# Batch 0's x tiles ahead of its context tiles, scales spread by a matmul, sums of batch 1 in other banks, and stores of batch 0 held, in a fused attention and expert kernel

## The edit

- The four scale and zero-point scalars are loaded as single numbers and spread over the 128 partitions by a product with ones into PSUM bank 7; before, four loads each wrote 128 partitions.
- SP loads the four x tiles of batch 0 first, then its context tiles. The work of quantizing and of moving transposed tiles is shared out anew among ACT, DVE and POOL, and each program is reordered to match.
- The row and column sums of batch 1 go to banks 5 and 4 (before 0 and 1), so they wait for other readers, and the PE order of both batches' products changes. All products of batch 1 now stand ahead of the first expert product.
- The stores of batch 0 wait until the eight raw slots hold the first weights of the third pair.

The diff, cut to its core:

```diff
-CTX_ORDER = {"act": [1, 2, 4, 6, 8, 9, 11, 15, 14],
-             "dve": [7],
-             "pool": [0, 3, 5, 10, 13, 12]}
+CTX_ORDER = {"act": [5, 8, 10, 11, 15, 14],
+             "dve": [2, 4],
+             "pool": [0, 1, 3, 6, 7, 9, 12, 13]}
 Q1_ORDER = {"act": [0, 1, 3, 4],
-            "dve": [2, 6],
-            "pool": [5, 7]}
-Q1T_ORDER = {"act": [0, 4, 5],
-             "dve": [1, 2, 3, 6, 7]}
+            "dve": [2, 7],
+            "pool": [5, 6]}
+Q1T_ORDER = {"act": [0, 1, 2, 5, 4, 7],
+             "dve": [3, 6]}
 H_ORDER = {"act": [],
            "dve": [],
            "pool": [0, 1, 2, 3]}
...
-Q1T_BANK = [4, 5, 4, 5, 4, 5, 4, 4]
+Q1T_BANK = [4, 5, 4, 5, 2, 3, 4, 4]
+CONST_BANK = 7
 GATE_BANK = 6
 ATT_BANK = [[0, 2, 4, 6], [2, 6, 0, 2]]
-COL_BANK = [6, 1]
-ROW_BANK = [7, 0]
+COL_BANK = [6, 4]
+ROW_BANK = [7, 5]
...
+            if b == 0:
+                for slot in range(RAW):
+                    eng.wait_ge(raw_in[slot], 16 * (2 + 2 * TOP_K + 1))
...
             load_x(1)
+            load_x(2)
+            load_x(3)
             load_ctx(0)
             load_ctx(1)
-            load_x(2)
-            load_x(3)
-            for c in range(2, KT):
-                load_ctx(c)
+            load_ctx(2)
+            load_ctx(3)
+            load_ctx(4)
+            load_ctx(5)
+            load_ctx(6)
+            load_ctx(7)
             load_x(4)
             load_x(5)
             load_ctx(8)
             load_ctx(9)
             load_x(6)
             load_x(7)
-            for c in range(10, CTXN):
-                load_ctx(c)
+            load_ctx(10)
+            load_ctx(11)
+            load_ctx(12)
+            load_ctx(13)
+            load_ctx(14)
+            load_ctx(15)
...
             with nc.allow_non_contiguous_dma(reason="small operands"):
-                for i, a in enumerate((s1, z1)):
-                    act.dma_start(qp[:, i:i + 1], a.to_broadcast([P, 1])).then_inc(scales1_in, 16)
-                for i, a in enumerate((s2, z2)):
-                    act.dma_start(qp[:, 2 + i:3 + i], a.to_broadcast([P, 1])).then_inc(scales2_in, 16)
-                act.dma_start(small[:, 0:NE], gate_w[D:D + 1, :]).then_inc(small_in, 16)
-                act.dma_start(small[:, NE:2 * NE], gate_b.rearrange("(a e) -> a e", a=1)
+                for i, a in enumerate((s1, z1, s2, z2)):
+                    act.dma_start(small[:, i:i + 1], a.rearrange("(a e) -> a e", a=1)).then_inc(scales_in, 16)
+                act.dma_start(small[:, 4:4 + NE], gate_w[D:D + 1, :]).then_inc(small_in, 16)
+                act.dma_start(small[:, 4 + NE:4 + 2 * NE], gate_b.rearrange("(a e) -> a e", a=1)
                               ).then_inc(small_in, 16)
...
-                dve.wait_ge(scales1_in, 16 * 2)
+                dve.wait_ge(scales_ps, 1)
+                then(V.tensor_copy(qp[:], ps[:, CONST_BANK, 0:4]))
                 V.reciprocal(inv1, qp[:, 0:1]).then_inc(inv1_ready, 1)
...
-                dve.wait_ge(scales2_in, 16 * 2)
...
+            x_stats(1)
             x_constant()
+            ctx_constants()
+            q1_scales(0, 1)
+            q1_scales(1, 1)
             x_offset()
-            q1_scales(0, 1)
-            ctx_constants()
-            x_stats(1)
+            term_constants()
+            x_stats(2)
+            quant_ctx(2)
+            x_stats(3)
+            quant_ctx(4)
             gate_weights()
-            x_stats(2)
-            x_stats(3)
-            q1_scales(1, 1)
-            term_constants()
             q1_scales(2, 2)
             quant_x(2)
-            load_q1T(1)
-            load_q1T(2)
             load_q1T(3)
-            quant_ctx(7)
             x_stats(4)
...
                 pe.wait_ge(q1_ready[e], count)
-                if i in (2, 3, 6):
+                if i in (2, 3):
                     wait_q1T(pe, i - 2)
                 elif i in (4, 5):
+                    pe.wait_ge(x1_ready, 2)
+                elif i == 6:
...
                     pe.wait_ge(row_hi, 2)
                     pe.wait_ge(col_hi, 2)
                 elif (b, t) == (1, 0):
-                    pe.wait_ge(x1_ready, 2)
+                    wait_q1T(pe, TT)
+                    wait_q1T(pe, TT + 1)
                 elif (b, t) == (1, 1):
                     pe.wait_ge(x1_ready, 4)
                 elif (b, t) == (1, 2):
-                    pe.wait_ge(row_hi, 4)
-                    pe.wait_ge(col_hi, 4)
+                    pe.wait_ge(hT_lo_ready, 2 * TT)
+                    pe.wait_ge(ratio_read, 1)
+                    pe.wait_ge(exp_in, 1)
                 elif (b, t) == (1, 3):
                     pe.wait_ge(x1_ready, TT + 1)
-
-            def wait_sum_banks():
-
-                pe.wait_ge(hT_lo_ready, 2 * TT)
-                pe.wait_ge(ratio_read, 1)
-                pe.wait_ge(exp_in, 1)
             def row_sums(b):
                 for t in range(TT):
                     wait_q1T(pe, b * TT + t)
                 if b:
-                    wait_sum_banks()
+                    pe.wait_ge(logitT_ready, 1)
                 for k in range(KT):
                     for c in range(2):
                         q = 32 * (2 * c + k % 2)
                     if b:
-                        wait_sum_banks()
+                        wait_q1T(pe, B * TT - 1)
...
-                wait_q1T(pe, 5)
+                pe.wait_ge(x1_ready, 3)
                 T.transpose(ps[:, B1T_BANK, 0:NE * KT], b1n[:], ident[0:NE * KT, 0:NE * KT]).then_inc(b1T_ps, 1)
             pe.wait_ge(const_ready, 7)
+            pe.wait_ge(scales_in, 16 * 4)
+            T.matmul(ps[:, CONST_BANK, 0:4], ones[0:1, :], small[0:1, 0:4], start=True, stop=True
+                     ).then_inc(scales_ps, 1)
             turn_gate_weights()
             transpose_q1(0)
-            column_sums(0, 0)
+            transpose_q1(1)
             codes_product(0, 0, 0)
             codes_product(0, 0, 1)
             codes_product(0, 0, 2)
-            transpose_q1(1)
+            codes_product(0, 1, 0)
+            codes_product(0, 1, 1)
+            codes_product(0, 0, 3)
+            codes_product(0, 1, 2)
+            codes_product(0, 1, 3)
+            codes_product(0, 1, 4)
+            column_sums(0, 0)
             column_sums(0, 2)
-            codes_product(0, 0, 3)
             codes_product(0, 0, 4)
+            column_sums(0, 4)
+            codes_product(0, 0, 5)
             transpose_q1(2)
             transpose_q1(3)
-            codes_product(0, 0, 5)
-            column_sums(0, 4)
             codes_product(0, 0, 6)
+            codes_product(0, 1, 5)
+            codes_product(0, 1, 6)
+            column_sums(0, 6)
             row_sums(0)
-            column_sums(0, 6)
-            codes_product(0, 1, 0)
+            codes_product(0, 0, 7)
             codes_product(0, 2, 0)
-            codes_product(0, 1, 1)
-            codes_product(0, 0, 7)
-            codes_product(0, 1, 2)
             codes_product(0, 2, 1)
-            codes_product(0, 1, 3)
+            codes_product(0, 2, 2)
+            codes_product(0, 2, 3)
+            codes_product(0, 2, 4)
             codes_product(0, 3, 0)
-            codes_product(0, 2, 2)
-            codes_product(0, 1, 4)
             add_terms(0, 0)
-            codes_product(0, 1, 5)
-            codes_product(0, 2, 3)
-            codes_product(0, 1, 6)
-            codes_product(0, 2, 4)
+            codes_product(0, 3, 1)
+            codes_product(0, 3, 2)
+            codes_product(0, 2, 5)
+            codes_product(0, 2, 6)
+            codes_product(0, 2, 7)
             codes_product(0, 1, 7)
-            codes_product(0, 2, 5)
             add_terms(0, 1)
-            codes_product(0, 2, 6)
-            codes_product(0, 3, 1)
-            codes_product(0, 2, 7)
-            codes_product(0, 3, 2)
             add_terms(0, 2)
             codes_product(0, 3, 3)
             codes_product(0, 3, 4)
             codes_product(0, 3, 5)
+            codes_product(0, 3, 6)
+            codes_product(0, 3, 7)
+            add_terms(0, 3)
             transpose_h(0, 0)
-            codes_product(0, 3, 6)
+            turn_bias()
             transpose_q1(4)
-            codes_product(0, 3, 7)
             transpose_q1(5)
-            add_terms(0, 3)
+            codes_product(1, 1, 0)
+            codes_product(1, 1, 1)
+            codes_product(1, 1, 2)
+            transpose_h(0, 1)
+            codes_product(1, 1, 3)
             codes_product(1, 0, 0)
-            codes_product(1, 0, 1)
-            transpose_h(0, 1)
-            codes_product(1, 0, 2)
-            turn_bias()
-            codes_product(1, 0, 3)
-            codes_product(1, 1, 0)
-            codes_product(1, 0, 4)
-            gate_product(0, 0)
-            codes_product(1, 1, 1)
-            transpose_h(0, 2)
-            codes_product(1, 1, 2)
-            gate_product(0, 1)
-            codes_product(1, 1, 3)
-            codes_product(1, 0, 5)
             codes_product(1, 1, 4)
```

(123 more changed lines are left out.)

## What the kernel has to compute

```python
q1 = fake_quant(layernorm(x), x1_scale, x1_zp)      # round, clip to 0..255, back to floats
q2 = fake_quant(ctx, x2_scale, x2_zp)
x = x + q1 @ q2                                     # 512x1024 by 1024x1024, for each batch
h = layernorm(x)
scores = softmax(concat(h, ratio) @ gate_w + gate_b) # ratio: mean |h| of late tokens over early
# the two best experts of token 0 serve the whole batch, each gated per token
x = x + sum_i top_val[i] * (f_e(h @ w1[e] + b1[e]) @ w2[e] + b2[e])   # tanh, gelu or silu
```

## Where the time went without the edit

| what | value |
|---|---|
| median of 3 runs | 414.55 us (413.21 to 415.19) |
| profiled execution: own time, span | 412.21 us, 410.5 us |
| PE busy | 389.2 us, 95% of the span |
| DVE busy | 329.7 us, 80% |
| ACT busy | 196.1 us, 48% |
| chain that ended last | PE 88%, DMA 5%, DVE 3% |
| PE clock granted | 1.00 |
| loads of ctx, 16 of 512 KB | 12.4 us from issue to landing |

### One profiled run, no edit

The page is one execution under the profiler, slowest core; times in us unless marked ns, Lnnn a source line. Parts: engine busy times, 40 slices in busy tenths (PEclk is TensorE's granted clock), DMA queues, the critical chain, the costliest instruction groups (busy, mean ns, idle before and its releaser), DMA issues.

```text
span 410.5 us, 5327 instructions
## 1 busy us (share of the span) xinstructions
PE 389.2 (95%) x1930; PEld 306.6 (75%) x1930; DVE 329.7 (80%) x513; ACT 196.1 (48%) x254; POOL 55.7 (14%) x76
## 2 busy tenths in 40 slices
PE   0799969999999999999999999999999999999996
PEld 0345646688887888888888887888888888888885
DVE  5889877248999996999699959695897965958983
ACT  1676835255255833372727337152576332525720
POOL 5637600000000000663100111000000000000000
PEclk9999999999999999999999999999999999999999
DMA  6994019706000877200001199500037671000112
GB/s 237 408 410 177 3 31 370 266 2 205 2 1 19 281 247 240 86 0 1 2 0 53 42 380 398 205 2 0 0 112 248 223 235 55 2 0 1 54 51 102
DMA packets 23893, 52.82 MB, mean 129 GB/s; under 512 B 2328, under 2 KB 2360, under 8 KB 23864
## 3 DMA queue, kind: packets, MB, share of 16 engines
q1 hardware_dynamic: 22592, 50.34, 34.6%
q0 software_dynamic: 640, 2.10, 1.3%
q10 hardware_dynamic: 632, 0.03, 0.1%
HBM read 48.26 MB, written 4.19 MB: 128 GB/s over the span
## 4 chain that ended last, share of the span: by engine, by line
PE 88%; DMA 5%; DVE 3%; issue 1%; ACT 1%; SPq 0%; ACTq 0%
PE ps L1566 42%; PE ps L1534 34%; PE ps L1337 7%; DMA raw<-in_L_ffn_w_dram 3%; DMA qp<-in_L_xattn_x_zp_dram 2%; PE ps L1383 2%; PE ps L1369 2%; DVE bn L776 1%; PE ps L1346 1%; PE ps L1265 1%; PE ps L1310 0%; PE ps L1404 0%; SPq L319 0%; DVE w_lo L942 0%; ACTq L652 0%
## 5 line engine op out<-in xcount | busy, mean ns | idle before, releaser
L620 ACT ACTIVATE w_hi<-raw 128x1024 fp32r<-128x1024 f32 x88 | 88.5, 1053 | 47.6 <-DVE raw L973 23.9
L942 DVE TENSOR_TENSOR w_lo<-raw,w_hi 128x1024 fp32r<-128x1024 f32 x88 | 103.5, 1219 | 5.3 <-ACT w_hi L620 5.0
L1566 PE MATMUL ps<-hT_hi,w_hi 128*128 128x512 f32 x256 | 100.4, 392 | 0.8 <-DVE w_lo L942 0.8
L1566 PE MATMUL ps<-hT_hi,w_lo 128*128 128x512 f32 x256 | 99.7, 389 | 0.0
L1566 PE MATMUL ps<-hT_lo,w_hi 128*128 128x512 f32 x256 | 99.6, 389 | 0.0
L1534 PE MATMUL ps<-w_hi,a_hi 128*128 128x512 f32 x224 | 87.7, 391 | 0.0
L1534 PE MATMUL ps<-w_hi,a_lo 128*128 128x512 f32 x224 | 87.2, 389 | 0.0
L1534 PE MATMUL ps<-w_lo,a_hi 128*128 128x512 f32 x224 | 87.2, 389 | 0.0
L710 ACT ACTIVATE act_f<-ps,b1T 128x512 f32<-128x512 f32 x32 | 22.1, 689 | 104.8 <-PE ps L1566 104.8
L1566 PEld LDWEIGHTS ps<-hT_hi,w_hi 128*128 128x128 f32 x256 | 48.1, 188 | 11.5 <-DVE w_lo L942 1.2
L1566 PEld LDWEIGHTS ps<-hT_hi,w_lo 128*128 128x128 f32 x256 | 48.0, 188 | 10.0
(11 more groups left out here) (150 smaller groups left out, 375.8 us busy)
## 6 DMA issues: line engine op xcount, KB each, us to landing
raw<-in_L_ffn_w_dram SPq DMA_DIRECT2D x64, 512.0 KB, 5.4
raw<-in_ctx_dram SPq DMA_DIRECT2D x16, 512.0 KB, 12.4
xres<-in_x_dram SPq DMA_DIRECT2D x8, 512.0 KB, 11.7
b2row<-in_L_ffn_b_dram SPq DMA_DIRECT2D x4, 512.0 KB, 6.6
out_dram<-xres POOLq DMA_DIRECT2D x8, 256.0 KB, 6.5
out_dram<-xres SPq DMA_DIRECT2D x8, 256.0 KB, 2.0
qp<-in_L_xattn_x_scale_dram ACTq DMA_DIRECT2D x2, 0.5 KB, 6.5
qp<-in_L_xattn_x_zp_dram ACTq DMA_DIRECT2D x2, 0.5 KB, 7.9
```

Source lines behind the costliest of these rows:

```text
L620: nc.scalar.activation(w_hi[n % SLOTS][:, 2 * c:2 * c + 2, :], region(q)[:, 2 * c:2 * c + 2, :], ACT.Copy).then_inc(w_hi_ready, 1)
L942: V.tensor_tensor(w_lo[n % SLOTS][:, 2 * c:2 * c + 2, :], region(n % QUARTERS)[:, 2 * c:2 * c + 2, :], w_hi[n % SLOTS][:, 2 * c:2 * c + 2, ...
L1566: last = T.matmul(ps[:, G1_BANK + f % 2, :], w[q % SLOTS][:, k % TT, fs], h[:, k, :], start=n == 0, stop=n == 3 * KT - 1)
```

## A guess before measuring

PE was taken to bound the kernel, so only its idle time could be won: 3.1 + 0.8 + 1.5 - 0.9 = 4.5 us, giving 410.0 us, with a range of 406.5 to 413.5 us.

## Timing with the edit

New time over old: 0.9842, so faster.

The changed kernel takes 407.76 us (406.77 to 408.52, 4 runs) against 414.26 us (413.21 to 415.19, 4 runs) of the kernel before. The ratio is 0.9842, 95% interval 0.981 to 0.9875, so it is faster by 1.6%, about 6.5 us. Its profiled execution took 406.77 us, with a span of 405.0 us; PE is busy 389.3 us of that, as before (389.2 us). PE does the same work and waits less.

The account below looks back on a forecast made before the run.

Parts of the forecast that it names:

- the term for the start: Start of the kernel: scales landing sooner as single numbers let quantizing start sooner, with a fuller ramp; 1.5 us gained.
- PE eats context as fast as it is loaded: At the start: PE soon uses context at loading speed, DMA being full from 15 to 22 us; limits the 1.5 us gain.
- The waits between the batches: Between the batches: PE's waits of 1.4 us for scores and 2.1 us for terms close, less 0.4 us; 3.1 us gained.
- 0.4 us for one bank: Between the batches: the third token tile of batch 1 still needs the banks of the sums; 0.4 us left for it.
- The held stores: Third pair: with stores held, weights have the DMA engines to themselves and PE's split-weight wait goes; 0.8 us gained.
- The charge for new waits: New PE order: h tiles stand closer together, so new waits were expected; 0.9 us charged against the gain.

## Looking back

### Why the prediction was right, and where its terms were off

The forecast was 410.0 us with a range of 406.5 to 413.5, from a sum of 4.5 us; measured are 407.76 us and 6.5 us. The direction and the range held, and each place where time was expected gave time. The sum was too small: the term for the start was half of what it gave, and a fall of TensorE's clock was not in the sum at all.

- **The main cause at the start is the four scales, not the order of loads.** The forecast took 1.5 us for an earlier start and a fuller ramp. With the scales loaded the old way in the changed kernel it took 411.63 us, 3.9 us more (3.4 us by the ratios); with the new scales alone in the kernel before it took 411.64 us, 3.0 us less than the 414.65 us of before on that chip. The term was mis-sized by half, because the reasoning stopped at "PE eats context as fast as it is loaded". It missed that the old loads also slow the bulk loads: with them 3.16 MB had arrived at 12 us, with single numbers 3.99 MB, and at the 396 GB/s of the later slices the difference is 2.1 us of loading, an estimate. Beside the four loads that each write 128 partitions with one number, 512 small packets, the rate fell as low as 14 GB/s for 1.8 us. How they bring that about is open: the small packets took 2.6% of the DMA engines' time there. No run parts the two effects, the late scales and the slow loads. The order of loads is worth nothing that can be measured: with the first two context tiles loaded ahead of the third and fourth x tile, as before, the changed kernel took 407.75 us.
- **The waits between the batches were priced by length, and a fall of the clock was not seen.** The forecast had 3.1 us for the waits of 1.4 and 2.1 us. In the traces the stretch became 2.0 us shorter, as new waits of 0.2, 0.4 and 1.1 us stand in it: the forecast had allowed 0.4 us for one bank and missed that the next token tile's bank waits for `attn_add`, which comes late as the three `add_terms` now stand together. But in most runs of before the waits cost more than their length: of its 21 runs taken beside the experiments, 19 had a mean clock of 0.996 or less, and all 21 runs of the five kernels with the sums of batch 1 in the new banks had 0.998 or more. With the sums put back in the old banks, the changed kernel took 410.43 us, about 2.6 us more, and six of its eight runs had 0.996 or less; the trace has the granted clock at 0.50 from 56 to 60 us and the stretch between the batches 3.8 us longer. In the kernel before with the new scales alone a trace shows 0.62 over 3.5 us and the stretch 1.36 us longer than in the profiled execution of before, which kept its clock. The profile that the forecast was made from was such a rare execution: 1.00 all the way, 412.21 us, where the timed runs had a median of 414.26 us. This is the step that failed: the waits were taken from a profile that lay 2 us below the median, and the gap wasn't asked about. That 3.1 us lies near what the runs gave (4.2 us alone, 2.6 us when undone) is partly luck: the new waits that were overlooked took time off, and the clock that was overlooked put time on. How much of the 19 runs' loss is the clock is argued: their mean clock doesn't say where in the run it fell, and only the two traces place it there.
- **The held stores: right, a little too small.** 0.8 us were forecast, for the one wait on split weights; the stretch at the third pair became 1.05 us shorter, 43.52 us against 44.57 us, and so in every kernel with the stores held. No run undid this part alone; that the stretch is 43.52 us in the five traces with the stores held and 44.57 to 45.10 us in the three without is the evidence.
- **The charge for new waits: right in kind, too small.** 0.9 us were charged. Up to the turn of the gate products 1.5 us of new waits came (the 3.0 us won at the start are what is left after them), one of 1.25 us where a product waits for a transposed tile that ACT moves, and 0.7 us in the first pair, where DVE delivers the low part of the activations late. Before, PE did 2.6 us of batch 1's attention products inside that pair, which may have given DVE time. Moving them is not the only cause of the 0.7 us: a wait at this place, of 0.5 to 1.6 us, stands in all six experiments, also in the two that leave the products where they were (0.7 us with the new scales alone, 0.8 us with the sums in the old banks). What makes it is open.
- **What wasn't forecast at all:** that most of the edit does nothing. The kernel before with the scales, the banks and the held stores alone took 406.73 us, against 407.76 us for the whole change. The new load order, the new sharing of the quantizing among ACT, DVE and POOL and the new PE order of batch 0 carry none of the gain that these runs could show; the two intervals, 0.9787 to 0.986 and 0.981 to 0.9875, overlap.

The main cause stated outright: about half of the 6.5 us (3.0 us alone, 3.4 to 3.9 us when undone) comes from getting four numbers onto 128 partitions by a product and not by 512 small writes, and most of the rest (4.2 us alone, 2.6 us when undone) from closing PE's waits between the batches, which in most runs went with a lower clock: halved for some 3.4 us in one trace that caught it (0.62 over 3.5 us, then 0.91 over 4.0 us) and for some 6.8 us in the other (0.67, 0.50, 0.50 and 0.63 over four windows of 2 us). The parts don't add up exactly: each alone lets a wait of 0.7 to 1.6 us appear in the first pair, and only the one with the new banks keeps the clock.

### What to carry to other kernels

A tiny load that writes every partition cost twice here: it landed late itself (the second scale usable at 11.36 us against 7.35 us), and the large loads beside it were slow for 1.8 us; load the numbers once and spread them with a product when PE is idle anyway. Before pricing waits from one profile, lay its time beside the median of the timed runs, and look at the mean clock of each: an execution that lies 2 us below the median can hide a cost that the change may remove. And when a large edit gains, run the parts that the trace can name by themselves before keeping the others.

### What the runs showed of the hardware that wasn't expected

TensorE's clock fell after a short wait: in the execution with the sums in the old banks the granted clock went from 1.00 to 0.50 at about 54.7 us, while PE was at work again after a wait of 1.47 us that had ended at 53.45 us; the next wait, of 1.63 us up to 57.54 us, began only after the fall. It came back between 60 and 62 us, with PE at work since 57.5 us. The fall didn't come in every execution: with waits of 1.4 and 2.1 us, PE busy 2.99 of 6.5 us, before's profiled one kept 1.00, and the kernel with the new scales alone, with the same waits, lost it only after the second. The Trainium skill, "TensorE: Matmul & The Clock Gate", Part 1, has the clock gate's own events at half rate or full rate only, never between; the 0.50 and 1.00 of these windows agree, and a window with 0.62 or 0.67 holds some of each. At the lower state four 512-column products, begun at 57.54 us, took 1.86 us; in the kernel before the same four, begun at 60.70 us at full clock, took 1.02 us.

Small loads went with slow large ones although the DMA engines had room: with four loads of one number each to 128 partitions, the large loads moved 0.12 MB between 3.6 and 5.4 us, where the changed kernel moved 0.72 MB, and both together kept the 16 engines busy for 27% of that time.
